# Cross-attention block on 8 cores: one more context range transposed on TensorE, loads reordered, filler products, new orders

## The chip, the cores and the metric

The kernel runs on all 8 cores of one Trainium2 chip (dies: cores 0 to 3 and 4 to 7). Every core handles 4 of the 32 batch items; nothing is exchanged between cores. The time of a run is the device time of its slowest core in microseconds (us). Engines: PE is TensorE (PEld its weight loads), DVE VectorE, ACT ScalarE, POOL GpSimd; SP only issues DMAs here.

## The reference

Two layers over `x` (32 x 56 x 256) and a context (32 x 1500 x 128):

```
# layer 0
memory_proj = context @ W_mem ;  scores = x . memory_proj / 16 ;  attn = softmax(scores)      # no mask
ctx0 = attn @ memory_proj ; gate = sigmoid([x, ctx0] @ W_gate + b_gate)
x = rmsnorm(x + gate * ctx0) * norm_w
# layer 1
q = layernorm(x) @ Wq / 8 ;  k, v = split(context @ Wkv)        # 16 heads of 64
attn = softmax(where(mask, q.k, most negative float))           # mask true only in a tail of each item's keys
x = x + tanh(attn_gate) * (attn @ v) @ Wo
x = x + tanh(ff_gate) * gelu(layernorm(x) @ W1) @ W2
```

## The kernel before

A core's 4 items form two halves, h = 0 and h = 1, of 2 items each; the 56 rows of an item are padded to 64, so that a half is 128 rows. Layer 0 absorbs `W_mem` into the query and works on the raw context. The 1500 keys are cut into 3 ranges (c = 0, 1, 2) of 500 keys, each loaded transposed (`ctxT[h][c]`, 500 KB) for the scores. For the weighted sum the context is also needed with the keys on partitions ("natural"). For half 0, range 0 is turned from `ctxT` by 8 TensorE transposes (`context_T`, L1101), copied out of PSUM by ACT (L400) and DVE (L697); ranges 1 and 2 are loaded (`load_natural`, 512 KB each). For half 1 all natural ranges are loaded (`load_ctx`, 768 KB each, two of them).

The program of each engine is an order written out by hand, with semaphores between the engines:

- **Front part** (before `fast()`). PE: `warm_up` (L1077), `queries0`, for half 0 `scores0` (L1113), `probs0_T` (L1120, transposes of the exponentials), `contexts0` (L1139), then `gate_weights` (L1094), `gate_rows` (L1152), `gate_bias`, `gate_z`, `gate_m` (L1168). Then come the scores of half 1 (`scores0(1, c)`, L1113), `rows1(0)` (L1172, transposes of the normalised rows), `queries1(0, ...)` (L1186, the 1024 query columns), `absorb(0, ...)` (L1200) and `probs0_T(1, ...)`. From the end of `gate_m(0)` a chain leads over DVE to `rows1(0)`: `gated`, `fused`, `scaled`, `spread` (ends in the moments, L767), `maxima0(1, 0)` and `maxima0(1, 1)` (L688, each waits for its scores), `hat(0)` (L772); POOL makes the two reciprocal roots meanwhile (`stats`, L321 to L329); `rms(0)` (L778) and `rows_in(0)` on DVE (L782) and ACT (L443) give `lnT`, for which `queries1` waits.
- **Fast part** (`fast()`, from the first L1214 on): layer 1 as 28 tiles of 128 query rows by 375 keys. Per tile: `score_tile` (L1214 to L1216, three products), `masked` (DVE, L801), `exp_tile` (ACT, L466), `reciprocal` and `normalise` (DVE), `probs_T` (PE, L1227), `probs_hi` (ACT, L475), `probs_lo` (DVE, L818), and per group of tiles `attend` (PE, L1242 to L1244) and `outputs_in` (ACT). A score tile waits until the DVE has read the tile before last. Half 1's `contexts0`, gate, rows and queries are woven in between, and at the end values, output projection and feed forward.
- **POOL**: `context_lo(h)` (L303, two SBUF inputs, waits for ACT's `context_hi(h)`, L387), `values_lo(h)` (L309, waits for ACT's `values_hi(h)`, L396), `stats`, four `mask_bias` (L314), in the order `context_lo(0)`, `values_lo(0)`, `stats(0)`, `context_lo(1)`, `mask_bias` x4, `values_lo(1)`, `stats(1)`.
- **SP** issues all loads in one queue, in the order of the calls below; the last 4 loads wait for other engines.

`pack1` is 384 KB, `mrow` 6 KB, `pack2` (`gate_w`) 256 KB, `pack3` (`rows`) 773 KB, the two halves of `wq` 512 KB each, `wkT` and `wv` 512 KB each, the mask tail 188 KB.

Of the kernel before, what the change touches and what calls it, by code (L numbers as in the profile page):

```python
# [6 lines left out]
KP = 125  # L7
# [4 lines left out]
def xattn_kernel(nc, xt_wmem, gate_w, rows, bias_row, ctxt_in, nat_in_d, ctx_in, mask, mask_tail, wq_in_d, wkt_in_d, wv_in_d, wo_in_d, w1_in_d,  # L12
# [9 lines left out]
    DT = D // 128  # L22
# [24 lines left out]
    with ExitStack() as stack:  # L47
# [8 lines left out]
        def sem(name):  # L56
# [9 lines left out]
        pack3 = sb("pack3", [128, DT * D + D + HALVES * D + D + NVEC])  # L66
        wgx = pack3[:, 0:DT * D].rearrange("p (t n) -> p t n", t=DT)
        wmT = pack3[:, DT * D:DT * D + D]
        rows3 = pack3[:, DT * D + D:]
# [7 lines left out]
        wq = sb("wq", [128, DT, H * DH])  # L77
        w1 = wq
# [79 lines left out]
        NATB = (3, 4)  # L158
# [8 lines left out]
        mrow_in, pack1_in, pack2_in, pack3_in, bias_in = [  # L167
            sem(n) for n in ("mrow_in", "pack1_in", "pack2_in", "pack3_in", "bias_in")]
# [11 lines left out]
        pe_nat, nat_T = [[sem(f"{n}{j}") for j in range(J)] for n in ("pe_nat", "nat_T")]  # L180
        nat_in = [sem(f"nat_in{c}") for c in (1, 2)]
# [54 lines left out]
        def _(sp):  # L236
# [9 lines left out]
            def load_natural(c):  # L246
                load(ctx0[:, c].rearrange("p j t e -> p (j t e)"), nat_in_d[c - 1], nat_in[c - 1])

            def load_wq(k):
                cols = slice(4 * 128 * k, 4 * 128 * (k + 1))  # L250
                load(wq[:, :, cols], wq_in_d[:, :, cols], wq_in[k])
# [127 lines left out]
        def _(act):  # L379
# [9 lines left out]
            def values_hi(h):  # L389
                if h:  # L390
                    for j in range(J):
                        act.wait_ge(ctx_in_s[j], 16)
                else:
                    act.wait_ge(nat_in[1], 16)
# [3 lines left out]
            def context_in(j):  # L398
                act.wait_ge(pe_nat[j], 1)
                nc.scalar.activation(ctx0[0:KP, 0, j].rearrange("p t e -> p (t e)"), ps[0:KP, NATB[j], :],  # L400
                                     ACT.Copy).then_inc(nat_T[j], 1)
# [25 lines left out]
            def gates_tanh():  # L427
                act.wait_ge(pack3_in, 16)
# [17 lines left out]
            def rows_in(h):  # L446
                act.wait_ge(pe_hatT, h + 1)
# [91 lines left out]
            def fast():  # L539
                exp_tile(0)  # L540
                exp_tile(1)
                probs_hi(0)
                probs_hi(1)
                exp_tile(2)
                exp_tile(3)
                exp_tile(4)
                probs_hi(2)
                gate(1)
                exp_tile(5)
                probs_hi(3)  # L550
                squares(1)
                probs_hi(4)
                exp_tile(6)
                outputs_in(0)
                exp_tile(7)
                exp_tile(8)
                outputs_in(1)
                exp_tile(9)
                rows_in(1)
                probs_hi(5)  # L560
                exp_tile(10)
                exp_tile(11)
                queries_in(1, 0)
                queries_in(1, 1)
                probs_hi(6)
                probs_hi(7)
                probs_hi(8)
                queries_hi(1, 0, 0)
                queries_hi(1, 0, 1)
                outputs_in(2)  # L570
                probs_hi(9)
                exp_tile(12)
                queries_hi(1, 1, 0)
                queries_hi(1, 1, 1)
                exp_tile(13)
                outputs_in(3)
                probs_hi(10)
                probs_hi(11)
                exp_tile(14)
                probs_hi(12)  # L580
                probs_hi(13)
                exp_tile(15)
                outputs_in(4)
                exp_tile(16)
                probs_hi(14)
                outputs_in(5)
                probs_hi(15)
                exp_tile(17)
# [481 lines left out]
        def _(pe):  # L1070
# [53 lines left out]
            def contexts0(h, c):  # L1124
# [8 lines left out]
                else:  # L1133
                    for j in range(J):
                        pe.wait_ge(nat_T[j], 1)
# [455 lines left out]
```

## Time and profile before

| | |
|---|---|
| runs shown, us | 134.25, 122.63, 122.75 (median 122.75) |
| the profiled execution, us | 122.95 |
| its spans by core 0 to 7, us | 121.1, 120.6, 120.7, 119.6, 120.2, 121.0, 119.1, 120.4 |
| its clock by core | 0.972 on six, 0.971 on core 6, 1.000 on core 3 |
| busy, core 0 | PE 108.9 us (90%), DVE 68.6, ACT 59.5, POOL 19.5 |
| chain that ended last | PE 73%, DMA 15%, SPq 6% |
| DMA | 13.04 MB, mean 108 GB/s over the span, 241 to 358 GB/s from 3 to 36 us |

The span goes from a core's first instruction to its last; the execution's time is 1.85 us above the span of its slowest core (122.95 against 121.1). The granted clock is a share of TensorE's full 2.4 GHz; 0.50 is 1.2 GHz. PE's busy time is modelled and matmuls overlap, so that 100% busy says that there was no gap, not that each matmul was quick.

### The profile page before, as it was taken

The page shows a single profiled execution, that of the slowest core. Times are in us where ns is not written, and L with a number is a line of the kernel's source. Part 1 is how long each engine was busy: PE and PEld are TensorE (multiplying, and loading weights), DVE is VectorE, ACT ScalarE, POOL GpSimd, SP SyncE. Part 2 cuts the span into 40 slices and gives each one's busy share as a digit, 9 for nine tenths or more (in the row PEclk, how much of TensorE's full clock was granted, in tenths as well). Part 3 has the DMA queues.
Part 4 walks back from the last instruction along what each step waited for, and adds up shares of the span by engine and source line. Part 5 has one row for each costly group of instructions (what it writes and reads, how often), then busy time and mean ns, then how long its engine had stood idle before and what let it go on. Part 6 is the DMA issues. An engine that isn't in the chain of part 4 may idle for free.

```text
span 121.0 us, 2294 instructions; the slowest of 8 cores (119.1 to 121.1 us)
## 1 busy us (share of the span) xinstructions
PE 108.9 (90%) x802; PEld 92.7 (77%) x802; DVE 68.6 (57%) x211; ACT 59.5 (49%) x149; POOL 19.5 (16%) x32
## 2 busy tenths in 40 slices
PE   6969989254999999979999999999999999999990
PEld 6734755011899787979999999999999888999960
DVE  0097751741215678798977899896997341311100
ACT  4008411104457537568756886977886335312200
POOL 3001360321994600005000000000000020020000
PEclk9999999995599999999999999999999999999999
DMA  4989999999981004500009000000000000000011
GB/s 117 241 262 311 317 313 306 284 358 331 281 298 56 5 0 135 211 0 0 5 0 338 8 0 5 3 0 0 5 0 0 3 0 5 0 3 0 3 51 51
DMA packets 3594, 13.04 MB, mean 108 GB/s; under 512 B 373, under 2 KB 762, under 8 KB 3194
## 3 DMA queue, kind: packets, MB, share of 16 engines
q1 hardware_dynamic: 3578, 12.85, 33.1%
q8 instruction: 8, 0.13, 0.4%
q14 instruction: 8, 0.07, 0.2%
HBM read 12.58 MB, written 0.26 MB: 106 GB/s over the span
## 4 chain that ended last, share of the span: by engine, by line
PE 73%; DMA 15%; SPq 6%; issue 3%; DVE 0%
DMA ctxT<-in_ctxt 15%; PE ps L1227 8%; PE ps L1186 7%; SPq L238 6%; PE ps L1266 6%; PE ps L1282 6%; PE ps L1291 6%; PE ps L1242 5%; PE ps L1214 5%; PE ps L1243 4%; PE ps L1244 4%; PE ps L1215 4%; PE ps L1216 4%; PE ps L1200 3%; PE ps L1258 3%
## 5 line engine op out<-in xcount | busy, mean ns | idle before, releaser
L466 ACT ACTIVATE ctxT<-ctxT,cmin 128x375 f32<-128x375 f32 x28 | 16.9, 605 | 4.0 <-DVE cmin L801 4.0
L801 DVE CUSTOM_DVE_ANT_0 ctxT<-ps,mbias 128x375 f32<-128x375 f32 x28 | 14.8, 541 | 4.2 <-PE ps L1216 4.1
L818 DVE TENSOR_TENSOR pT_lo<-ps,pT_hi 125x384 fp32r<-125x384 f32 x28 | 14.9, 550 | 4.0 <-ACT pT_hi L475 4.0
L475 ACT ACTIVATE pT_hi<-ps 125x384 fp32r<-125x384 f32 x28 | 13.0, 489 | 5.2 <-PE ps L1227 5.2
L1227 PE MATMUL ps<-ident,ctxT 128*125 128x128 f32 x84 | 12.7, 273 | 0.0
L1242 PE MATMUL ps<-pT_hi,cn_hi 125*128 125x256 f32 (+1 forms) x36 | 11.8, 329 | 0.9 <-issue 0.9
L1113 PE MATMUL ps<-ctxT,q0T 128*64 128x500 f32 x24 | 7.2, 681 | 5.3 <-issue 4.2
L1227 PEld LDWEIGHTS ps<-ident,ctxT 128*125 128x125 f32 x84 | 11.7, 187 | 0.2 <-issue 0.2
L812 DVE TENSOR_SCALAR ctxT<-ctxT,rsum 128x375 f32<-128x375 f32 x28 | 11.6, 414 | 0.6
L1214 PE MATMUL ps<-cT_hi,q_hi 128*128 128x376 f32 x28 | 11.0, 393 | 0.0
L1243 PE MATMUL ps<-pT_lo,cn_hi 125*128 125x256 f32 (+1 forms) x36 | 10.8, 300 | 0.0
L1244 PE MATMUL ps<-pT_hi,cn_lo 125*128 125x256 f32 (+1 forms) x36 | 10.8, 299 | 0.0
L1186 PEld LDWEIGHTS ps<-lnT,wq 128*128 128x128 f32 x64 | 8.6, 221 | 1.7 <-issue 1.6
L1215 PE MATMUL ps<-cT_lo,q_hi 128*128 128x376 f32 x28 | 9.3, 334 | 0.0
L1216 PE MATMUL ps<-cT_hi,q_lo 128*128 128x376 f32 x28 | 9.3, 334 | 0.0
L1186 PE MATMUL ps<-lnT,wq 128*128 128x112 f32 x64 | 9.0, 307 | 0.0
L1266 PE MATMUL ps<-wo,vT 128*128 128x256 f32 x32 | 8.3, 383 | 0.0
L480 ACT ACTIVATE oT<-ps 128x256 f32<-128x256 f32 (+1 forms) x12 | 5.0, 421 | 6.5 <-PE ps L1244 6.3
L334 POOL TENSOR_SCALAR small<-mv 128x1 f32<-128x1 f32 x2 | 0.5, 228 | 48.2 <-DVE mv L767 48.2
L1242 PEld LDWEIGHTS ps<-pT_hi,cn_hi 125*128 125x128 f32 x36 | 6.8, 188 | 1.6 <-issue 1.0
L1282 PEld LDWEIGHTS ps<-ffT,wq 128*128 128x128 f32 x64 | 7.5, 192 | 0.3
L1282 PE MATMUL ps<-ffT,wq 128*128 128x112 f32 x64 | 7.6, 274 | 0.0
(121 smaller groups left out, 198.7 us busy)
## 6 DMA issues: line engine op xcount, KB each, us to landing
ctxT<-in_ctxt SPq DMA_DIRECT2D x6, 500.0 KB, 10.4
ctx<-in_ctx SPq DMA_DIRECT2D x2, 768.0 KB, 19.2
ctx<-in_nat SPq DMA_DIRECT2D x2, 512.0 KB, 10.8
wq<-in_wq SPq DMA_DIRECT2D x2, 512.0 KB, 16.2
ctxT<-in_w SPq DMA_DIRECT2D x1, 1024.0 KB, 8.2
wo<-in_wo SPq DMA_DIRECT2D x1, 1024.0 KB, 6.2
wq<-in_w SPq DMA_DIRECT2D x1, 1024.0 KB, 5.8
pack<-in_rows SPq DMA_DIRECT2D x1, 773.0 KB, 12.8
```

What stands on the lines that cost most here:

```text
L466: nc.scalar.activation(v, v, ACT.Exp, bias=cmin[:, n:n + 1], scale=-1.0, accum_out=sums[:, n:n + 1]).then_inc(a_exp, 1)
L801: v.tensor_tensor_reduce(out=sc[:, n % RING, :], in0=ps[:, SB[n % 2], ODD:ODD + CH], in1=mbias[:, b, :], scale=-1.0, scalar=-NEG, op0=ALU. ...
L818: v.tensor_tensor(pT_lo[0:KP, u % 2, :, cols], transposed(n), pT_hi[0:KP, u % 2, :, cols].bitcast(fp32), ALU.subtract).then_inc(v_pT, 1)
L1186: ins = mm(ps[:, QB[h][k], i * T:(i + 1) * T], wq[:, t, hp * 128:(hp + 1) * 128], lnT[:, t, :], start=(t == 0), stop=(t == DT - 1))
L1214: mm(bank, q_hi[:, b, cols], cT_hi[:, b, :], start=True, stop=False)
L1215: mm(bank, q_hi[:, b, cols], cT_lo[:, b, :], start=False, stop=False)
L1227: ins = tr(ps[0:KP, TBANK + n % TB, t * 128:(t + 1) * 128], sc[:, n % RING, t * KP:(t + 1) * KP], ident[:, :])
L1242: mm(ps[:, OB, 0:w], cn_hi[0:KP, b, t, :], hi, start=(t == 0), stop=False)
L1243: mm(ps[:, OB, 0:w], cn_hi[0:KP, b, t, :], lo, start=False, stop=False)
L1244: ins = mm(ps[:, OB, 0:w], cn_lo[0:KP, b, t, :], hi, start=False, stop=(t == KT - 1))
L1266: ins = mm(ps[:, ATTB[h], 0:D], vT[:, h, j].rearrange("p j s -> p (j s)"), wo[:, j, :], start=(j == 0), stop=(j == HP - 1))
L1282: ins = mm(ps[:, W1B[h][k], i * T:(i + 1) * T], w1[:, t, f * 128:(f + 1) * 128], ffT[:, t, :], start=(t == 0), stop=(t == DT - 1))
```

## The change

- `context_T` and `context_in` take a range: half 0's natural range 1 is turned on PE as well (8 more transposes, in `NATB` banks 5 and 7), and copied out of PSUM by ACT (item 0) and DVE (item 1). Only natural range 2 is still loaded; the load of range 1 is gone.
- `pack3` holds only `gate_x` (384 KB) now; the rows, norm weights and vectors come as a load of their own, `rows3` (389 KB), behind `ctxT[1][0]`. `fused`, `gates_tanh` and ACT's `rows_in` wait for it.
- The halves of `wq` lie contiguous in HBM and SBUF. The order of the loads was `ctxT[1][0]`, `wq` 0, `ctxT[1][1]`, `wq` 1, `ctxT[1][2]`; it is `ctxT[1][0]`, `rows3`, `ctxT[1][1]`, `wq` 0, `ctxT[1][2]`, `wq` 1.
- `filler(n)` on PE: n fp32 products of 128 x 128 on a constant tile into bank 2, whose result nobody reads: 5 before `rows1(0)`, 2 behind it, 2 behind `scores0(1, 2)`.
- New orders on PE, ACT and DVE, in the front part and in `fast()`. ACT's `context_hi(1)` now stands ahead of `rows_in(0)`; DVE's `queries_lo(0, 1, 1)` moves into `fast()`.

```diff
-        NATB = (3, 4)
+        NATB = ((3, 4), (5, 7))
...
-            load_natural(1)
-            load_natural(2)
+            load_natural()
             load(pack2[:, :], gate_w, pack2_in)
-            load(pack3[:, :], rows, pack3_in)
+            load(pack3[:, :], gate_x, pack3_in)
             load(bgate[0:1, :], bias_row, bias_in)
             load_ctxT(1, 0)
+            load(rows3[:, :], rows, rows_in_s)
+            load_ctxT(1, 1)
             load_wq(0)
-            load_ctxT(1, 1)
+            load_ctxT(1, 2)
             load_wq(1)
-            load_ctxT(1, 2)
...
             squares(0)
+            context_hi(1)
             rows_in(0)
-            context_hi(1)
...
+            def filler(n):
+
+                for _ in range(n):
+                    mm(ps[:, 2, 0:128], warm[:, :], warm[:, :], start=True, stop=True)
...
+            def context_T(c, j):
                 pe.wait_ge(p_const, 1)
-                pe.wait_ge(ctxT_in[0][0], 16)
+                pe.wait_ge(ctxT_in[0][c], 16)
                 for t in range(4):
-                    ins = tr(ps[0:KP, NATB[j], t * 128:(t + 1) * 128], ctxT[:, 0, 0, j, t * KP:(t + 1) * KP],
+                    ins = tr(ps[0:KP, NATB[c][j], t * 128:(t + 1) * 128], ctxT[:, 0, c, j, t * KP:(t + 1) * KP],
                              ident[:, :])
...
             scores0(0, 0)
-            context_T(0)
-            context_T(1)
+            context_T(0, 0)
+            context_T(0, 1)
             scores0(0, 1)
+            context_T(1, 1)
             probs0_T(0, 0)
             any_general()
+            context_T(1, 0)
             scores0(0, 2)
+            probs0_T(0, 1)
             contexts0(0, 0)
-            probs0_T(0, 1)
+            contexts0(0, 1)
             probs0_T(0, 2)
-            contexts0(0, 1)
...
             scores0(1, 1)
+            filler(5)
             rows1(0)
+            filler(2)
             scores0(1, 2)
+            filler(2)
             queries1(0, 0, 0)
```

In `fast()` (ACT, DVE, PE) only the order of the calls changes, for instance at its start on PE:

```diff
                 score_tile(0)
                 contexts0(1, 0)
                 score_tile(1)
+                score_tile(2)
                 contexts0(1, 1)
-                score_tile(2)
+                score_tile(3)
                 contexts0(1, 2)
                 probs_T(0)
+                gate_rows(1)
                 probs_T(1)
```

**First place: PE, from the second scores of half 0 to the gate** (L1113 / L1122 scores, L1101 / L1110 turning the context, L1120 / L1129 turning probabilities, L1139 / L1150 contexts). Before:

```order
L1113 MATMUL ps<-ctxT,q0T 64x500 x2
L1120 MATMUL ps<-ident,p 125x128 x4
L1089 MATMUL ps<-one,flags 1x1
L1113 MATMUL ps<-ctxT,q0T 64x500 x2
L1139 MATMUL ps<-ctx,p0T 64x128 x8
L1120 MATMUL ps<-ident,p 125x128 x8
L1139 MATMUL ps<-ctx,p0T 64x128 x8
L1094 MATMUL ps<-pack 128x256 x2
```

and in the changed program:

```order
L1122 MATMUL ps<-ctxT,q0T 64x500 x2
L1110 MATMUL ps<-ident,ctxT 125x128 x4
L1129 MATMUL ps<-ident,p 125x128 x4
L1097 MATMUL ps<-one,flags 1x1
L1110 MATMUL ps<-ident,ctxT 125x128 x4
L1122 MATMUL ps<-ctxT,q0T 64x500 x2
L1129 MATMUL ps<-ident,p 125x128 x4
L1150 MATMUL ps<-ctx,p0T 64x128 x16
L1129 MATMUL ps<-ident,p 125x128 x4
L1103 MATMUL ps<-pack 128x256 x2
```

Eight transposes have come in ahead of the third scores of half 0, and the contexts of ranges 0 and 1 stand together.

**Second place: PE, from the first scores of half 1 to the queries** (L1085 is the filler, L1172 / L1183 the row transposes, L1186 / L1196 the queries). Before:

```order
L1113 MATMUL ps<-ctxT,q0T 64x500 x4
L1172 MATMUL ps<-ident,ya 128x128 x2
L1113 MATMUL ps<-ctxT,q0T 64x500 x2
L1186 MATMUL ps<-lnT,wq 128x112 x16
L1200 MATMUL ps<-qT,wkT 128x112 x16
```

and in the changed program:

```order
L1122 MATMUL ps<-ctxT,q0T 64x500 x4
L1085 MATMUL ps<-yd 128x128 x5
L1183 MATMUL ps<-ident,ya 128x128 x2
L1085 MATMUL ps<-yd 128x128 x2
L1122 MATMUL ps<-ctxT,q0T 64x500 x2
L1085 MATMUL ps<-yd 128x128 x2
L1196 MATMUL ps<-lnT,wq 128x112 x16
L1210 MATMUL ps<-qT,wkT 128x112 x16
```

The useful work is the same in the same order; the fillers stand in three places between. An fp32 product here is two rows of the trace.

## Rows read from the trace of the kernel before

**Rows 1.** Spans and mean granted TensorE clock by core.

```profile
core 0: 121.1 us, clock 0.972
core 2: 120.7 us, clock 0.972
core 3: 119.6 us, clock 1.000
```

**Rows 2.** Windows, core 0: engines' busy us (instructions), clock, DMA share, GB/s.

```profile
27.40:31.00 3.60, 2.00 (x5) 0.46 (x5) 0.42 (x2) 1.27 (x2) 1.16 (x1) 0.50 0.97 314
57.00:110.00 53.00, 53.00 (x422) 49.50 (x421) 36.38 (x118) 33.50 (x87) 1.59 (x4) 1.00 0.07 21
```

**Rows 3.** Chain that ended last, core 0: start us, us, what.

```profile
21.49 0.99 PE ps L1113 x4
22.48 2.04 issue
24.51 1.07 PE ps L1113 x4
...
26.67 0.69 PE ps L1172 x2
...
29.00 1.93 PE ps L1113 x4
30.93 4.87 PE ps L1186 x32
...
39.28 0.17 PE ps L1214
...
51.37 0.88 issue
```

**Rows 4.** The same chain on core 3, 24 to 38 us.

```profile
24.49 0.45 PE ps L1168 x2
...
28.64 0.44 PE ps L1172 x2
29.08 0.99 PE ps L1113 x4
30.07 3.75 PE ps L1186 x32
...
37.30 0.17 PE ps L1214
```

**Rows 5.** The same chain on core 2, 21 to 39 us.

```profile
21.71 0.99 PE ps L1113 x4
...
38.50 0.17 PE ps L1214
```

**Rows 6.** Timeline, core 0: start, us, instruction, [idle before <- what ended it].

```profile
1.05 3.36 PE L1077 MATMUL ps<-yd 128*128 128x128 f32 x14 [1.05 <-DVE yd L1027]
...
8.76 1.14 PE L1101 MATMUL ps<-ident,ctxT 128*125 128x128 f32 x8
...
18.54 0.20 ACT L429 ACTIVATE gates<-pack 128x2 f32<-128x2 f32 x1 [2.46 <-DMA pack<-in_rows]
...
28.93 0.83 ACT L387 ACTIVATE cT_hi<-ctxT 128x752 fp32r<-128x752 f32 x1 [1.09 <-DMA ctxT<-in_ctxt]
```

**Rows 7.** Timeline, core 3, 8 to 30 us.

```profile
8.40 1.93 PE L1113 MATMUL ps<-ctxT,q0T 128*64 128x500 f32 x4 [2.23 <-DMA ctxT<-in_ctxt]
...
26.91 0.18 DVE L767 BATCH_NORM_AGGREGATE mv<-bst 128x2 f32<-128x6 f32 x1
...
29.03 0.35 DVE L778 TENSOR_SCALAR x<-x,small 128x256 f32<-128x256 f32 x1 [0.44 <-POOL small L329]
```

**Rows 8.** Timeline, core 3, 18 to 21 us.

```profile
18.35 1.86 POOL L309 TENSOR_TENSOR cn_lo<-ctx,cn_hi 125x768 fp32r<-125x768 f32 x1 [3.00 <-ACT cn_hi L396]
18.37 1.86 DVE L721 TENSOR_SCALAR v<-w,rsum 128x3 f32<-128x3 f32 x1
...
20.88 1.09 PE L1139 MATMUL ps<-ctx,p0T 125*64 125x128 f32 x16 [0.61 <-DVE p0T L706]
```

More of the change, by code:

```diff
@@ L866, in general_path @@
             def general_path():
+                queries_lo(0, 1, 1)
                 probs0_in(1, 2)
@@ L892, in fast @@
                 masked(0)
+                queries_lo(0, 1, 1)
+                probs0_in(1, 2)
                 masked(1)
-                probs0_in(1, 2)
+                masked(2)
                 reciprocal(0)
@@ L897, in fast @@
                 reciprocal(1)
+                masked(3)
                 normalise(1)
                 contexts0_in()
-                masked(2)
+                reciprocal(2)
+                normalise(2)
                 probs_lo(0)
+                reciprocal(3)
                 contexts0_T_in(1)
                 probs_lo(1)
-                reciprocal(2)
-                masked(3)
+                probs_lo(2)
+                normalise(3)
+                gated(1)
                 masked(4)
-                normalise(2)
-                reciprocal(3)
+                fused(1)
+                probs_lo(3)
+                scaled(1)
                 masked(5)
-                normalise(3)
+                spread(1)
+                masked(6)
+                masked(7)
                 reciprocal(4)
-                normalise(4)
-                gated(1)
-                fused(1)
-                scaled(1)
-                probs_lo(2)
-                masked(6)
-                probs_lo(3)
-                probs_lo(4)
-                masked(7)
-                spread(1)
+                hat(1)
                 masked(8)
                 masked(9)
+                rows_in(1)
+                normalise(4)
+                masked(10)
+                masked(11)
                 reciprocal(5)
-                hat(1)
+                rms(1)
                 normalise(5)
                 reciprocal(6)
-                rows_in(1)
-                masked(10)
-                masked(11)
                 normalise(6)
@@ L936, in fast @@
                 reciprocal(9)
+                probs_lo(4)
                 normalise(9)
+                masked(12)
                 reciprocal(10)
+                normalise(10)
                 probs_lo(5)
-                normalise(10)
                 reciprocal(11)
                 normalise(11)
-                rms(1)
+                queries_lo(1, 0, 0)
+                reciprocal(12)
+                queries_lo(1, 0, 1)
+                masked(13)
                 probs_lo(6)
@@ L1009, in fast @@
                 normalise(25)
+                probs_lo(22)
+                probs_lo(23)
                 reciprocal(26)
@@ L1451, in fast @@
                 attention_out(0, 3)
+                attend(11)
                 values(1, 0)
-                attend(11)
+                values(1, 1)
                 pe.wait_ge(v_pT, TILES - 2)
                 attention_out(1, 0)
-                values(1, 1)
                 attention_out(1, 1)
@@ L1584 @@
                            kind="ExternalInput").ap()
-            for name in ("xt_wmem", "gate_w", "rows", "bias", "ctxt", "nat", "ctx", "mask", "tail", "wq", "wkt", "wv", "wo", "w1", "w2")]
+            for name in ("xt_wmem", "gate_w", "gate_x", "rows", "bias", "ctxt", "nat", "ctx", "mask", "tail", "wq", "wkt", "wv", "wo", "w1", "w2")]
     args.append(nc.dram_tensor("out_rows", (2, 128, D), mybir.dt.float32, kind="ExternalOutput").ap())
```

307 lines of the change are left out of this document (151 added, 156 removed).

## The prediction, made before the changed kernel ran

> **What bounds the kernel now.** I read the spans by core first [rows 1]. Core 0 is the slowest with 121.1 us; core 3 alone kept the full clock (1.000) and needed 119.6. In the windows of core 0 [rows 2] the reader is to see two things: from 57 to 110 us PE has no gap at all (53.00 of 53.00 us), and from 27.4 to 31 us it is busy for 2.00 of 3.60 us at a granted clock of 0.50, 1.2 GHz. So the fast part is bound by PE's own work, and time can only be found ahead of it. The chain of waits on core 0 [rows 3] shows where. I call C the end of `gate_m(0)`; it is 21.49 here. The first scores of half 1 run, PE then stands for 2.04 us until `ctxT[1][1]` is there at 24.51, again until `rows1(0)` at 26.67, and once more until `ctxT[1][2]` at 29.00. After these three gaps the last scores take 1.93 us instead of 0.99 to 1.07 and the queries 4.87. The fast part starts at 39.28.
>
> Core 3 is the comparison that the change asks for [rows 4]: there C came late, at 24.94 (24.49 + 0.45), and the loads were there when they were wanted. `rows1(0)` started at C + 3.70, the last scores took 0.99, the queries started at 30.07 = C + 5.13 and took 3.75, and the fast part started 7.23 later, at 37.30. It started 2 us before core 0 although C was 3.45 us later.
>
> **The loads.** By the sizes of the calls, 6468 KB had to land up to and with `ctxT[1][2]`, now 5444: 512 KB less by the natural range, 512 less because `wq` 1 moves behind it. `ctxT[1][1]` has 5456 before and 4432 now. The rows' load has 3943 before, 3932 now, so what waits for it waits as long. Rows 6 give the pace: 3943 KB at 18.54, 6468 at 28.9, so 2525 KB in 10.4 us or 243 KB/us; the window's 314 GB/s [rows 2] is 307 KB/us. 1024 KB less are 4.2 us by the one and 3.3 by the other. `ctxT[1][2]` lands at 24.7 to 25.6 and `ctxT[1][1]` at about 21. `wq` 1 has 5968 KB before, 5956 now, and stays the same; it is wanted 2 us into the queries, `wq` 0 (4944 KB, so about 23) at their start. Every later load comes 512 KB earlier.
>
> **The turned range.** PE gets 8 transposes more. Eight took 1.14 us [rows 6]. They stand ahead of the third scores of half 0, from which the chain over the maximum, the exponentials and the contexts leads to C, and PE has next to no gap there, so all of it is on the path. The DVE copy out of PSUM now stands ahead of the one that `contexts0(0, 0)` needs; by following the order I take 0.1 for it. Together 1.25; bounds 0.5, if part of it falls into PE's waits for DVE, and 2.3, if the eight ran at half the clock. ACT's copy lies in its waits. C becomes 22.74 on core 0. The landing of range 2 comes earlier and is not what ends a wait.
>
> **From C to the fast part.** Nothing of the DVE chain changes but the order of two maxima, and the data are there: both scores follow C at once (needed 23.8, landed about 21), and the last ones at C + 4.6 = 27.3 (landed 25.6 at the latest). ACT does `context_hi(1)`, 0.83 us [rows 6], ahead of `rows_in(0)`; it must start by C + 4.15 - 0.83 = 26.1, half a microsecond after the later landing. So I take core 3's distances: C + 5.13 to the queries, 7.23 more to the fast part. The fillers: a query row is 3.75 / 32 = 0.117 us [rows 4], a filler is two rows, 0.23. Five of them (1.2 us) lie in the gap between the scores' end at C + 2.06 and `rows1(0)` at C + 3.70, at no cost; if that gap closed they would cost 1.2. The other four are on PE's path: 0.94. That they could cost nothing is the lower bound (PE then waits for `lnT`), 4 x 0.48 = 1.9 the upper, from 14 warm-up rows in 3.36 us [rows 6]. With them the gap ahead of `rows1(0)` is 0.5 us, where core 3 had 1.6 and kept its clock; core 0 had 2.04, 1.1 and 1.6 us in a row and lost it.
>
> Core 0: 22.74 + 5.13 + 0.94 + 7.23 = 36.04, 3.24 us earlier than 39.28. Core 2 [rows 5]: C 21.71 + 1.25 = 22.96, fast part at 36.26 instead of 38.50.
>
> **The fast part.** The same instructions in a new order, with PE as the bound. The one gap on core 0 is 0.88 us at 51.37, ahead of `attend(0)`, which waits for DVE's `probs_lo(2)`. In the new order three `probs_lo` come well before it and that gap should go. In return score tiles 6 to 11 now follow one another with only `rows1(1)` between, each waiting for DVE to read the tile before last, with the moments, `hat(1)` and `rows_in(1)` in DVE's way. I give back half: -0.4 us, between -0.9 and +0.9. `queries_lo(0, 1, 1)` moves behind the first `masked`, wanted only by tile 3. Later DVE has slack (36.38 busy of 53 us) [rows 2], and the tail keeps its order of dependence; both at zero, covered by PE's work.
>
> **The sum.** From the fast part's start to the end core 0 took 81.8 us (121.1 - 39.28), core 2 82.2 (120.7 - 38.50). Core 0: 36.04 + 81.8 - 0.4 = 117.4. Core 2: 36.26 + 82.2 - 0.4 = 118.1, then the slowest. The profiled execution lies 1.85 above its span, so 119.9; I say 120.0. That is 2.95 us below the profiled execution's 122.95, which itself lies 0.2 above the median of 122.75; against the median 2.2%.
>
> **A: as summed.** The waits for `ctxT` go, the clock stays: 120.0, own range 119.0 to 120.9, chance 0.50.
>
> **B: a core that starts at half the clock becomes the slowest.** On core 3 the first scores waited 2.23 us for their load and took 1.93 [rows 7], twice as long as later ones. That made its C late. Today this costs nothing, since the loads are late anyway; once the loads do not bind, C does. There the transposes add 1.14. One loss goes: at 18.37 a DVE operation on 3 values per partition took 1.86 us beside POOL's `values_lo(0)`, and PE waited 0.61 for what followed [rows 8]; in the new order the sums follow the maximum directly and come ahead of POOL's start. C = 25.5, fast part at 25.5 + 13.30 = 38.8, and with core 3's 82.3 us behind it (119.6 - 37.30) less 0.4, 120.7, so 122.6. One core of eight did this in the one execution seen. Chance 0.26.
>
> **C: the new orders stall PE.** Two or three more gaps like the one of 0.88 add 1.8 to 2.6 us: 121.7 to 122.5. For it: nothing in the trace shows the new order. Against it: DVE's slack. Chance 0.11.
>
> **D: the load comes no earlier.** `context_hi(1)` at 28.93 holds up `rows_in(0)`, so that `lnT` is ready at 30.2; scores 1.93 from 29.0 and two fillers 0.96 give 31.9, queries 4.87, 3.48 more: 40.25, and 123.5. The change would then only have added work. Against it stand 1024 KB. Chance 0.04.
>
> **E: slower, by POOL.** With `ctxT[1][2]` early, POOL's `context_lo(1)` is ready as soon as `stats(0)` ends. On core 3 `rms(0)` started at 29.03, 1.94 us after the moments were done at 27.09 [rows 7], right behind POOL's last root. If `context_lo(1)` gets in first, about 1.86 us like its sibling [rows 8], `rms(0)` and DVE's `rows_in(0)` stand behind it: lnT at C + 6.7, 0.6 us lost, 120.6 and no more. It is worse if `hat(0)` has not started by then, that is if `scores0(1, 1)` starts after about C + 2, 24.7 on core 0: `rows1(0)` at C + 6.4, the clock lost, then 0.69 + 0.96 + 1.93 + 0.96 + 4.87 + 3.48 to C + 19.3, and 125.9. Before, these scores started at 24.51, with 1024 KB more ahead. Chance 0.05. The Trainium skill (SBUF — State Buffer, Who interferes with whom) states that a VectorE operation which uses both port pairs, or has two SBUF inputs, and a GpSimd operation exclude each other, and whichever starts first holds the ports to its end; rows 8 agree with 1.86 us on both.
>
> **F: the fillers don't hold the clock.** Scores +0.94, four fillers +1.0, queries +1.12: 3.06 us, 123.0. Chance 0.04.
>
> **How the numbers follow.** About 2% is what a measurement of this kernel can tell from no change; faster means below 120.3. Four fifths of A lie there: 0.40. The rest of A, B, C, D and F lie within 2%: 0.55. E: 0.05. The likeliest case gives 120.0. The range goes down to A's 119.0 and up to 122.9, which takes in B and C and leaves out E, most of D and half of F.
>
> **What would show it.** On core 0: no wait of PE for `ctxT[1][1]` and `ctxT[1][2]`, a granted clock of 1.00 from 24 us on, queries in 3.7 to 3.8 us, C at about 22.7, the fast part at about 36 and PE without a gap over 0.5 us in it. Wrong would be: C later than 24, first scores of 1.9 us on the slowest core (B), gaps ahead of L1224 in the fast part (C), `cT_hi` for half 1 after 27 us (D), a DVE `hat` or `rms` of about 2 us (E), queries of nearly 5 us (F).

## The result and the profile after

The changed kernel takes 121.16 us (median of 4 runs, 120.25 to 121.59), the kernel before 123.66 in the same session (4 runs, 122.63 to 134.25). The ratio is 0.986, interval 0.9813 to 0.9907: 0.9 to 1.9% faster, a gain, but below the 2% at which the prediction would have called it faster. Executions in which a whole die runs slower, as the one of 134.25, count in the medians and are left out of every ratio. The profiled execution took 120.98 us. The forecast was 120.0, range 119.0 to 122.9.

Spans and mean granted clock by core, changed kernel, against [rows 1]:

```profile
core 0: 115.7 us, clock 0.998
core 1: 118.1 us, clock 0.986
core 6: 119.2 us, clock 0.971
```

Core 0 is 5.4 us faster than before, and that is not the result: core 6 sets the time, 3.5 us behind core 0. In the four executions the fastest core needed 115.4 to 115.7 us, the slowest 119.2, 118.4, 119.8 and 119.5. Before, all eight lay within 119.1 and 121.1.

The chain that ended last, share of the span by engine, page of the changed kernel (before: PE 73%, DMA 15%, SPq 6%):

```profile
PE 87%; DMA 5%; DVE 4%; issue 1%; SPq 1%; DVEq 0%
```

The same chain on core 0, against [rows 3]: start us, us, what. L1179 is the last product of `gate_m(0)` (its end is C), L1183 `rows1(0)`, L1122 the last scores of half 1, L1196 the queries, L1224 the fast part:

```profile
20.62 0.45 PE ps L1179 x2
...
24.82 0.44 PE ps L1183 x2
...
25.70 0.99 PE ps L1122 x4
...
27.47 3.80 PE ps L1196 x32
...
34.74 0.17 PE ps L1224
```

and two windows of core 0 (columns as in [rows 2]):

```profile
27.40:31.00 3.60, 3.53 (x32) 3.56 (x32) 0.92 (x4) 2.54 (x7) 3.44 (x3) 1.00 1.01 323
57.00:110.00 53.00, 53.00 (x414) 50.15 (x413) 32.95 (x102) 31.52 (x80) 1.59 (x4) 1.00 0.05 19
```

No wait for `ctxT[1][1]` or `ctxT[1][2]` is left, the granted clock is 1.00 instead of 0.50 where the queries begin, and they take 3.80 us instead of 4.87. The fast part is still without a gap.

Core 6 had its trouble 20 us earlier. PE on core 6 (timeline; L1122 scores, L1110 transposes of the context), and the clock there in a window:

```profile
7.95 1.94 PE L1122 MATMUL ps<-ctxT,q0T 128*64 128x500 f32 x4 [2.33 <-DMA ctxT<-in_ctxt]
9.81 2.07 PE L1110 MATMUL ps<-ident,ctxT 128*125 128x128 f32 x8
11.81 1.94 PE L1122 MATMUL ps<-ctxT,q0T 128*64 128x500 f32 x4
```

```profile
8.00:11.00 3.00, 3.00 (x9) 1.43 (x10) 1.01 (x5) 0.00 (x0) 0.00 (x0) 0.50 0.99 307
```

PE stood for 2.33 us until its first 500 KB of context were there, and what followed until about 14 us ran at 1.2 GHz: scores 1.94 us where core 0 needs 1.06. Of the 3.62 us between the two cores, 0.72 is the later load (first scores at 7.95 against 7.23) and 2.90 the slow stretch: from the first scores to C it is 16.74 us on core 6 and 13.84 on core 0. The rest of core 6's chain is core 0's, 3.62 us later:

```profile
24.24 0.45 PE ps L1179 x2
...
31.09 3.80 PE ps L1196 x32
...
38.36 0.17 PE ps L1224
```

The third thing to see is a collision on core 0 (timeline; L779 is `rms(0)`, L302 `context_lo(1)`, L783 `rows_in(0)`):

```profile
25.14 1.77 POOL L302 TENSOR_TENSOR cT_lo<-ctxT,cT_hi 128x752 fp32r<-128x752 f32 x1
25.20 1.86 DVE L779 TENSOR_SCALAR x<-x,small 128x256 f32<-128x256 f32 x1 [0.44 <-POOL small L328]
...
26.99 0.38 DVE L783 TENSOR_SCALAR lnT<-ps,rows 128x112 f32<-128x112 f32 x1
```

`rms(0)` took 0.35 us before [rows 7]. POOL's own operation starts 0.06 us ahead of it and holds it for 1.5 us. All eight cores of this execution show it. `context_lo(1)` was ready because its load had landed at 23.28 (the start of `context_hi(1)`), where the prediction had 24.7 to 25.6.

### The profile page after: what moved, and what is told of

Same layout as the page of the kernel before. It is cut to its first block, busy times and chain, and to the rows that moved or that the text cites. A ratio compares the mean times of both kernels' runs of the same rounds, so it can differ in the third digit from the quotient of the medians.

```text
span 119.2 us, 2357 instructions; the slowest of 8 cores (115.6 to 119.2 us)
## 1 busy us (share of the span) xinstructions
PE 111.1 (93%) x828; PEld 95.2 (80%) x828; DVE 71.3 (60%) x212; ACT 60.2 (51%) x150; POOL 19.4 (16%) x32
## 4 chain that ended last, share of the span: by engine, by line
PE 87%; DMA 5%; DVE 4%; issue 1%; SPq 1%; DVEq 0%
PE ps L1237 8%; PE ps L1196 6%; PE ps L1276 6%; PE ps L1292 6%; PE ps L1301 6%; DMA ctxT<-in_ctxt 5%; PE ps L1150 5%; PE ps L1122 5%; PE ps L1224 5%; PE ps L1252 4%; PE ps L1253 4%; PE ps L1254 4%; PE ps L1226 4%; PE ps L1225 4%; PE ps L1210 3%; PE ps L1268 3%
## 5 line engine op out<-in xcount | busy, mean ns | idle before, releaser
L1237 PE MATMUL ps<-ident,ctxT 128*125 128x128 f32 x84 | 13.3, 277 | 0.0
L1224 PE MATMUL ps<-cT_hi,q_hi 128*128 128x376 f32 x28 | 10.7, 382 | 0.5 <-DVE cmin L802 0.3
L1122 PE MATMUL ps<-ctxT,q0T 128*64 128x500 f32 x24 | 7.9, 755 | 2.3 <-DMA ctxT<-in_ctxt 2.3
L1196 PE MATMUL ps<-lnT,wq 128*128 128x112 f32 x64 | 7.7, 275 | 0.1
L1196 PEld LDWEIGHTS ps<-lnT,wq 128*128 128x128 f32 x64 | 7.4, 192 | 0.3 <-issue 0.3
L1301 PE MATMUL ps<-ctxT,vT 128*128 128x256 f32 x32 | 7.4, 380 | 0.0
```

The source lines that it names most:

```text
L1196: ins = mm(ps[:, QB[h][k], i * T:(i + 1) * T], wq[:, k, t, i * 128:(i + 1) * 128], lnT[:, t, :], start=(t == 0), stop=(t == DT - 1))
L1224: mm(bank, q_hi[:, b, cols], cT_hi[:, b, :], start=True, stop=False)
L1237: ins = tr(ps[0:KP, TBANK + n % TB, t * 128:(t + 1) * 128], sc[:, n % RING, t * KP:(t + 1) * KP], ident[:, :])
L1301: ins = mm(ps[:, YB[h], 0:D], h1T[:, h, f].rearrange("p j s -> p (j s)"), w2[:, f, :], start=(f == 0), stop=(f == FT - 1))
```

## The experiments

C is always the end of `gate_m(0)`, the tail the time from the first L1224 of that kernel to the end of the core's span. All ratios are to the kernel before, with their 95% interval.

**x0_after**: the changed kernel, once more.

> The changed kernel again, as the base for the others on this chip. Theory W: on most cores the fast part starts at about 35 us and the span is 115.5 to 116.5; one to three cores lose the full clock while they wait for the first scores' load, their first scores take 1.6 to 1.9 us instead of 1.06, and they end at 117 to 119.5; the slowest of them is the time, 120.3 to 121.6. Rival: the late cores are always the same ones and late for another reason (their loads land late).

Measured: 120.29 us (119.85 to 122.09), ratio 0.9804 (0.9729 to 0.988). Spans of 114.9 to 118.0; cores 1, 2 and 3 had early scores of 1.94, 1.32 and 1.45, 1.85 us, and are the slowest three. So it is not core 6 that is slow, but whichever cores lose the clock that time. Core 0 shows the collision's condition: its load landed at 24.27, POOL's operation came 0.20 us behind `rms(0)`, which took 0.35, and its fast part starts at C + 13.30, not 13.67.

**x1_gap6**: six fillers where PE waits for the first context.

```diff
             queries0()
+            filler(6)
             scores0(0, 0)
```

> Six more filler products on PE between queries0 and the first scores, where PE waits 1.8 to 2.3 us for the first load of the context. Theory W (the idle time there costs the clock): no core shows first scores over 1.1 us, all spans are 115.5 to 117, the time is 117.5 to 118.5, 2% below the changed kernel. Rival (which cores fall is a matter of when the load lands, and fillers only delay): fillers run at half the clock on some cores, 2.9 us instead of 1.4, and the first scores start up to 1.5 us later: 121 to 122.

Measured: 119.11 us (118.44 to 119.79), ratio 0.9684 (0.9585 to 0.9782). PE on its core 1 (timeline; L1085 the filler):

```profile
4.94 1.50 PE L1085 MATMUL ps<-yd 128*128 128x128 f32 x12
8.51 1.06 PE L1122 MATMUL ps<-ctxT,q0T 128*64 128x500 f32 x4 [2.07 <-DMA ctxT<-in_ctxt]
```

The load is as late as on core 6 above and PE still stands for 2.07 us behind the fillers, but the scores take 1.06. Seven cores ran them at 1.06. Core 7 is the slowest with 118.0, and there the fillers themselves ran at about half pace, so that the first scores stood behind them until 9.55 and took 1.24:

```profile
6.86 2.77 PE L1085 MATMUL ps<-yd 128*128 128x128 f32 x12
```

This is the rival of the expectation, on one core of eight, and the expected 117.5 to 118.5 us was missed. The medians put the price of case B of the prediction at about 1.2 us (against x0_after); the two intervals overlap slightly.

**x2_nofill**: the changed kernel with its nine fillers taken out.

```diff
             scores0(1, 1)
-            filler(5)
             rows1(0)
-            filler(2)
             scores0(1, 2)
-            filler(2)
             queries1(0, 0, 0)
```

> The changed kernel without its nine filler products. If they hold the clock in the stretch from 22 to 28 us: windows with a granted clock of 0.5 there, scores of half 1 and queries up to 2.5 us longer on some cores, 121 to 123. If the loads coming earlier is what holds it: the clock stays, four fillers less on PE's path, queries start 0.9 us earlier, each core's span about 0.9 below the changed kernel's, the time about 120.

Measured: 123.15 us (122.39 to 124.77), ratio 1.0016 (0.9971 to 1.0061): all of the gain is gone. The timeline of core 4 (L1196 queries):

```profile
28.70 0.44 PE L1183 MATMUL ps<-ident,ya 128*128 128x128 f32 x2 [1.93 <-DVE ya L773]
29.02 1.77 POOL L302 TENSOR_TENSOR cT_lo<-ctxT,cT_hi 128x752 fp32r<-128x752 f32 x1
...
29.09 1.85 DVE L779 TENSOR_SCALAR x<-x,small 128x256 f32<-128x256 f32 x1 [0.45 <-POOL small L328]
30.86 0.38 DVE L783 TENSOR_SCALAR lnT<-ps,rows 128x112 f32<-128x112 f32 x1
...
31.35 5.42 PE L1196 MATMUL ps<-lnT,wq 128*128 128x112 f32 x32 [1.22 <-DVE lnT L783]
```

and a window of core 0:

```profile
28.00:31.00 3.00, 3.00 (x16) 3.00 (x15) 0.16 (x1) 1.43 (x4) 2.84 (x3) 0.50 1.00 335
```

Two gaps (1.93 us ahead of `rows1(0)`, 1.22 ahead of the queries, the second made by the collision), then 1.2 GHz and queries of 5.4 to 6.9 us on every core. The loads come as early as in the changed kernel, and without the fillers nothing of the gain is left.

**x3_oldfast**: the changed front part with the old orders of `fast()` on PE, ACT and DVE (and `queries_lo(0, 1, 1)` ahead of it again).

> The changed front part with the old orders of the fast part on PE, ACT and DVE. From the first score tile to the end the changed kernel needs 80.8 to 81.0 us, the old one 81.8 to 82.8. If the new orders give that: spans 1.0 to 1.4 us above the changed kernel's on every core, 122.0 to 122.8. If it comes from the front part (loads out of the way earlier): spans as in the changed kernel.

Measured: 122.16 us (120.59 to 137.5), ratio 0.9922 (0.9873 to 0.9971). Fast parts start at 34.6 to 35.8 on the six cores that kept the clock, as in the changed kernel, but the tails are 81.5 to 81.9 us instead of 80.7 to 81.0. The old gap is back in the chain of core 0, here ahead of `attend(0)`; it was 0.88 us at 51.37 before [rows 3]:

```profile
46.85 0.92 issue
```

So the new fast orders give 0.9 us, and this gap is nearly all of it. The medians of x3 and x0 differ by 1.87 us; the rest is not in the tails, and no run explains it.

**x4_loadnat**: the changed kernel with natural range 1 loaded again and its 8 transposes and 2 copies gone.

```diff
-            load_natural()
+            load_natural(1)
+            load_natural(2)
...
             scores0(0, 1)
-            context_T(1, 1)
             probs0_T(0, 0)
             any_general()
-            context_T(1, 0)
             scores0(0, 2)
```

> The changed kernel with natural range 1 loaded again and its eight transposes gone. If the 512 KB matter: the scores of half 1 wait for their load again on some cores (ctxT[1][1] and [1][2] 1.6 to 2.1 us later), the gate starts later by the later load, 121.5 to 122.5. If the reordered loads alone free PE: C comes 0.3 to 1.1 us earlier, spans as in the changed kernel or up to 1 us less, 119.5 to 120.5.

Measured: 121.51 us (121.07 to 121.77), ratio 0.9899 (0.9843 to 0.9955). Four cores had spans of 114.2 to 116.1, the fastest better than any of the changed kernel, though two of them waited for `ctxT[1][1]` again (0.56 and 0.78 us); two others lost the clock early and took 119.7 and 119.4. Its interval overlaps that of the changed kernel, so this run alone doesn't price the turned range. Its PE rows do (core 2; L1120 scores):

```profile
6.60 1.06 PE L1120 MATMUL ps<-ctxT,q0T 128*64 128x500 f32 x4 [0.97 <-DMA ctxT<-in_ctxt]
...
8.75 1.06 PE L1120 MATMUL ps<-ctxT,q0T 128*64 128x500 f32 x4
...
10.48 1.06 PE L1120 MATMUL ps<-ctxT,q0T 128*64 128x500 f32 x4
```

From the first to the third scores it is 3.88 us here, 3.79 on core 3 of this run, and 4.86 in the changed kernel (7.23 to 12.09 on its core 0). The turned range puts 1.0 to 1.1 us on PE's path. From the third scores to C it is 8.98 to 8.99 us on every core of the changed kernel. Here it is 8.99 on cores 1 and 7, 9.07 to 9.46 on three others, on core 2 with a wait for the gate's weights, and 10.57 to 10.58 on cores 0, 5 and 6. On those three the DVE operation `v` (3 values per partition) took 1.78 to 1.79 us beside POOL's `values_lo(0)`, the collision of [rows 8]; in the changed kernel it took 0.23 on all eight cores. So nothing of the 1.06 comes back on a core without that collision (core 7: 12.79 us from the first scores to C against 13.84), and with it the loaded range is the dearer one by 0.5.

**x5_wqfirst**: each half of `wq` ahead of `ctxT[1][1]` and `ctxT[1][2]` again, as in the kernel before.

> The changed kernel with the old order of the late loads (query weights 0 ahead of ctxT[1][1], query weights 1 ahead of ctxT[1][2]). 512 KB more stand ahead of each, 1.6 to 2.1 us. If the load order matters: ctxT[1][2] lands at 25 to 27 instead of 23.3, context_hi(1) holds up rows_in(0), lnT and the queries come 1 to 2 us later on most cores, 121.5 to 122.5. If the range alone gave enough room: as the changed kernel, 120.3.

Measured: 120.78 us (119.7 to 121.21), ratio 0.9842 (0.9772 to 0.9913), the same as the changed kernel. The range that is no longer loaded already makes the room; the place of `wq` adds nothing to it that can be measured.

**y1_nofill_wait**: no fillers, and POOL starts `context_lo(1)` only when `rms(0)` is done.

```diff
             def context_lo(h):
+                if h:
+                    pool.wait_ge(v_x1, 1)
                 pool.wait_ge(a_cT, h + 1)
```

(and the fillers out as in x2_nofill)

> The kernel without fillers, in which POOL additionally waits for rms(0) before context_lo(1), so that the 1.86 us operation of DVE beside POOL should be 0.35 again and lnT ready 1.5 us earlier. Without fillers the queries waited 1.22 us for it and then ran at half the clock (up to 6.8 us instead of 3.8). Theory P (this wait is what costs the clock): queries 3.6 to 3.8 us on every core, spans 3 us less than without this edit, the time about 120. Rival (the 1.9 us gap ahead of rows1(0) costs it): only 1.5 us come back, queries stay at 5 to 7 us, 121.5 to 122.5.

Measured: 120.47 us (119.81 to 121.11), ratio 0.9827 (0.975 to 0.9905), 2.7 us less than x2_nofill by the medians, 2.3 by the ratios. With the collision away, the queries start at C + 5.2 to 5.4 instead of C + 6.4, and three of the eight cores keep the clock (3.75 us); the other five take 5.1 to 5.4. Nearly all that the missing fillers cost in x2_nofill comes back by this one wait: the second gap, which the collision makes, did more harm than the first. 1.2 us of it is the wait itself (queries at C + 6.4 instead of C + 5.2), the rest the clock behind it. Without fillers the first gap, 1.9 us ahead of `rows1(0)`, still loses the clock on most cores, not on all.

**y2_gap6_wait5**: six fillers behind `queries0`, POOL's wait, and of the nine late fillers only the five ahead of `rows1(0)`.

> The changed kernel with six fillers in the first gap, POOL waiting for rms(0) before context_lo(1), and of the nine fillers only the five ahead of rows1(0). If PE's path is what is left: queries start 1.0 us after rows1's end instead of 2.2 us, 0.9 to 1.0 us less on every core than with all nine, spans 114.5 to 116.5, the time 117.5 to 118.5. If the four late fillers hold the clock: queries at half the clock on some cores, 119 to 122.

Measured: 117.55 us (117.18 to 117.69), ratio 0.9587 (0.9534 to 0.964), the fastest of all and better than both kernels. Its slowest and fastest core:

```profile
core 0: 115.9 us, clock 0.997
core 4: 114.1 us, clock 1.000
```

The timeline of core 2 (L781 `rms(0)`, L304 `context_lo(1)`):

```profile
25.41 0.35 DVE L781 TENSOR_SCALAR x<-x,small 128x256 f32<-128x256 f32 x1 [0.45 <-POOL small L330]
25.68 0.39 DVE L785 TENSOR_SCALAR lnT<-ps,rows 128x112 f32<-128x112 f32 x1
25.84 1.78 POOL L304 TENSOR_TENSOR cT_lo<-ctxT,cT_hi 128x752 fp32r<-128x752 f32 x1 [0.47 <-DVE x L781]
```

All first scores took 1.06, the queries start at C + 5.17 and take 3.75 on every core, and the fast part starts at C + 12.40. These are core 3's distances before [rows 4], which the prediction had used.

**y4_wait**: the changed kernel with POOL's wait alone.

> The changed kernel with one wait more: POOL's context_lo(1) starts only once DVE's rms(0) is done. Theory (the long rms(0) lies beside PE's scores and fillers, which end 0.14 us before the queries start): rms(0) falls from 1.86 to 0.35 us, the queries start 0.1 to 0.2 us earlier against C, the time falls by 0.1 to 0.3 us, which cannot be told from the changed kernel. Rival (the port costs what the prediction's case E gave it): 0.6 us or more earlier, C + 5.8 instead of C + 6.4 for the queries.

Measured: 120.77 us, four runs of 119.71 to 121.77, for which no interval came out. On its cores that kept the clock the queries start at C + 6.26 and the fast part at C + 13.29, where the changed kernel has 6.40 and 13.67. The collision costs 0.38 us in the changed kernel, between the theory and the rival. The theory had looked at the start of the queries alone (0.14); they also run in 3.56 us instead of 3.80.

**x6_before_wqlate**: the kernel before with one pair of lines of the queue exchanged twice.

```diff
-            load_wq(0)
             load_ctxT(1, 1)
-            load_wq(1)
+            load_wq(0)
             load_ctxT(1, 2)
+            load_wq(1)
```

> The kernel before with ctxT[1][1] and ctxT[1][2] ahead of the halves of wq in the queue, nothing else. Theory (waits for loads go, but without fillers the clock is lost in the DVE chain from C to rows1(0), as in the changed kernel without its fillers): no wait of PE for ctxT[1][1] over 0.5 us, rows1(0) at C + 3.7 to 4.2, queries 5 to 5.7 us, fast part 37 to 38.5 on the slowest core, tail 81.8: 121.0 to 122.5, at most 1.5% faster than before. Rival (the wait was the whole loss): queries 3.75 us, C + 12.4 for the fast part, 34 to 35.5, 119 or less on cores that start at full clock.

Measured: 121.63 us (120.97 to 135.82), ratio 0.9934 (0.9893 to 0.9974). The chain of its core 5 (lines as in the kernel before; C = 20.82 + 0.45 = 21.27):

```profile
20.82 0.45 PE ps L1168 x2
...
24.98 0.44 PE ps L1172 x2
25.41 1.48 PE ps L1113 x4
26.89 4.87 PE ps L1186 x32
```

The data are there, `rows1(0)` is at C + 3.71, and the last scores and queries still run slowly, as the queries do on four of the eight cores (4.87 to 5.38 us). Earlier loads alone give 0.7%: the theory held. `rms(0)` took 0.35 us on all eight cores, here and in z2 below: in the old order ACT's `context_hi(1)` stands behind `rows_in(0)`, so POOL's `context_lo(1)` is not ready in time to collide. The collision comes with the change's new order on ACT. The changed kernel with that one line put back was not run.

**x8_before_fillers**: the kernel before with the changed kernel's nine late fillers and nothing else. The expectation speaks of six more behind `queries0`; these were not in this kernel but in z1_before_gap6_fill below.

> The kernel before, with nothing changed but fillers on PE: six behind queries0 and the 5 + 2 + 2 of the changed kernel. Theory (fillers hold the clock, but before the change PE also stands for ctxT[1][1] and ctxT[1][2], which they do not bring earlier): all cores start with scores of 1.06 us, C at 20.6 to 21.7; the 2 us wait for ctxT[1][1] stays, rows1(0) is at 25.5 to 26.7 plus up to 1.2 for the five fillers, the clock is lost in some cores; fast part 38 to 39.5, tail 81.8, so 121.5 to 123.0, same as before. Rival (fillers alone give it): queries 3.8 us on all cores, fast part below 37, 120.5 or less.

Measured: 121.72 us (121.45 to 123.39), ratio 0.9927 (0.9889 to 0.9964). Four cores ran their first scores in 1.76 to 1.94 us, against the expectation, for want of the six. Core 0 had run its first scores at full pace (1.06), stood 2.72 us for the data, and ran the scores behind that wait in 1.91 (L1118 scores, L1082 fillers, L1177 `rows1(0)`):

```profile
22.29 2.72 issue
25.01 1.91 PE ps L1118 x4
26.92 2.08 PE ps L1082 x10
29.00 0.22 PE ps L1177 x2
```

**z1_before_gap6_fill**: the same with the six early fillers too.

> The kernel before with six fillers behind queries0 and the 5 + 2 + 2 of the changed kernel, nothing else (x8_before_fillers had the nine late ones only). Theory (fillers cannot bring ctxT[1][1] and ctxT[1][2], which set rows1(0) and the last scores): no core has first scores over 1.3 us, C at 20.5 to 22.5, but rows1(0) at 26.5 to 29 on every core, as on the warm cores of x8_before_fillers (26.6 to 29.0), fast part 36.3 to 38.5, tail 81.6: 120.5 to 121.5 us. Rival (the first clock loss was all that was left): rows1(0) at C + 3.7, fast part at C + 13.3, 35 to 36 on the slowest core, 119.3 or less.

Measured: 121.17 us (120.64 to 122.32), ratio 0.9882 (0.9733 to 1.0031). All first scores 1.06, all clocks 0.986 to 1.000, and `rows1(0)` at 25.9 to 27.4. Its slowest core, 3:

```profile
23.06 1.48 issue
...
27.58 1.72 issue
```

Both waits of [rows 3] are there, for `ctxT[1][1]` and `ctxT[1][2]`, with the clock held. Fillers alone (1.2%, interval up to no gain) can't be told from earlier loads alone (0.7%).

**z2_before_wqlate_gap6_5**: the kernel before, with x6's order of the queue, six early fillers and five ahead of `rows1(0)`; no turned range, no new orders, no wait of POOL.

> The kernel before with ctxT[1][1] and ctxT[1][2] ahead of the halves of wq in the queue, six fillers behind queries0 and five ahead of rows1(0); natural range 1 is still loaded, all orders are the old ones. Theory (load order and fillers make the front part's whole gain, the turned range none): first scores 1.06 us on all cores, rows1(0) at C + 3.7 to 4.2, queries 3.75 us from C + 5.2, fast part 33.5 to 35.5, tail the old 81.6 to 82.2, which is 0.9 above that of the new orders: 118.0 to 119.0 us. Rival (without the turned range the loads are late): waits for ctxT[1][1] or ctxT[1][2] of over 0.5 us on most cores, 120 or more.

Measured: 119.13 us (118.84 to 119.53), ratio 0.971 (0.9612 to 0.9808), 0.13 above the expected 118.0 to 119.0. Cores 5, 6 and 7 have `rows1(0)` at C + 3.70 and the queries at C + 5.13, at full pace, as here core 5 (C = 21.39):

```profile
25.09 0.44 PE ps L1177 x2
25.53 0.99 PE ps L1118 x4
26.52 3.75 PE ps L1191 x32
```

Core 2 waited 0.70 us ahead of its last scores, core 4 waited 0.57 us for `ctxT[1][1]` and 1.41 for `ctxT[1][2]`, with `rows1(0)` at C + 3.94: the loads are barely in time. Tails are 81.5 to 82.5, the old ones. Earlier loads (x6, 0.7%) and fillers (z1, 1.2%, uncertain by its interval) give 2.9% together. Part of the excess over 1.9% is not their working together: z2 leaves out the four fillers that stand on PE's path in z1, about 0.9 us or 0.7%.

**y5_loadnat_gap6_wait5**: y2_gap6_wait5 with natural range 1 loaded.

> The fastest version so far (117.55 us: six fillers behind queries0, POOL waits for rms(0), only five fillers ahead of rows1(0)), with natural range 1 of half 0 loaded again and its eight transposes and copies gone. Theory (with the clock held, the turned range only costs: from the first scores to C it took 13.84 us with the transposes and 13.1 to 13.3 without): C 0.5 to 0.7 us earlier, queries at C + 5.2, the tail 0.2 to 0.5 longer from the later loads; 117.0 to 117.6, the same or 0.5% faster. Rival (512 KB more bring back the waits for ctxT[1][1] and ctxT[1][2], so the turned range pays): rows1(0) later than C + 4.2 or a wait ahead of the last scores, 118.3 or more.

Measured: 117.81 us (117.61 to 119.44), ratio 0.9623 (0.9519 to 0.9726); y2 has 0.9587 (0.9534 to 0.964). Theory and rival both fall short: the old waits came back on core 5 alone (0.46 us, `rows1(0)` at C + 4.19), and no gain came out that can be measured. The missing transposes are worth what the theory says on two cores: from the first scores to C core 5 takes 12.78 us and core 3 12.8, against 13.84 to 13.85 on six cores of y2. The other six take 14.34 to 14.49. On each of them `v` collides with POOL's `values_lo(0)`, as here on core 0, which costs 1.6 us from the third scores to C (10.58 against 8.99 on core 5):

```profile
15.42 1.85 POOL L311 TENSOR_TENSOR cn_lo<-ctx,cn_hi 125x768 fp32r<-125x768 f32 x1 [0.18 <-ACT cn_hi L398]
15.51 1.79 DVE L724 TENSOR_SCALAR v<-w,rsum 128x3 f32<-128x3 f32 x1
```

In y2 `v` starts 0.06 to 0.07 us ahead of `values_lo(0)` on all eight cores and takes 0.23. So, on this evidence, the turned range pays for its transposes more by where it puts these two operations than by its 512 KB. Whether a wait of POOL ahead of `values_lo(0)` would do the same with the range loaded was not run. The first scores also stood later here (median 8.2 us, against 7.5 in y2); on cores 0, 1, 4 and 7 they stand right behind the six fillers, which took 1.67 to 2.13 us instead of 1.50. Core 3, whose scores began at 6.80, had a span of 113.1, the shortest of all.

## Why the prediction was right and wrong

**Case A as the likeliest (wrong; the step that failed).** The prediction made a core that runs at half the clock from its first scores an exception, because "one core of eight did this in the one execution seen", gave it 0.26, and counted on core 2 as the slowest. The sum for core 2 priced a core that keeps the clock from its first scores on; what was measured is that core 6 lost it there, and sets the time with 119.2 us against core 2's 115.9. So the gain came out at 1.4%, not at the 2.2 to 2.4 that were forecast. The count does not bear the exception out. In the changed kernel's profiled execution four of eight cores (1, 5, 6, 7) lost the clock that early. Over the eleven profiled executions without early fillers (before, after, x0, x2 to x6, x8, y1, y4) 39 of 88 cores had a first or second pair of scores above 1.2 us, and there was at least one in each execution. The kernel ends with its slowest of eight cores, so B is not a rival but the rule. In the five executions with six early fillers (x1, y2, y5, z1, z2) it was one core of 40, and slightly (1.24). That the clock is the cause, and that it can be held, is shown by x1 and y2: with the load as late as on core 6 (8.51 on x1's core 1) it is 13.84 us from there to C.

**The size of B.** Its mechanism was right, its time was not: 122.6 against 120.98. C came at 24.69, not 25.5 (-0.8); from there to the fast part it was 13.67, not 13.30 (+0.4, the collision); the tail was 80.84, not 81.9 (-1.1).

**C, the turned range and the orders (over-sized, terms missing).** The prediction put 1.25 us on C. The transposes are 1.06, as eight should be, and nothing of it comes back as PE time (x4, y5). What comes back is a collision less: `v` ran long beside POOL's `values_lo(0)` on 30 of 56 cores in the seven profiled executions with the range loaded (before, x4, x6, x8, y5, z1, z2), and on none of 72 in the nine with it turned. But C came earlier, at 21.07 on core 0, not at 22.74. Its first scores stood 0.54 us earlier (7.23 against 7.77). Before, it waited for `ctxT[0][1]` until 10.37, which made 0.53 us, and that wait is gone. And the new order on PE shortens the way from the third scores to C from 9.39 to 8.98 us, 0.41 that the prediction had at nothing.

Core 2's C was put at 22.96 and came at 21.36. Of its 1.60 us, 0.28 is the earlier first scores, 0.19 the transposes, 0.41 the order and some 0.73 the collision of [rows 8], which core 2 had too (`v` 1.84 us before, 0.23 after). The prediction takes that loss off in case B and forgets it in the sum for core 2.

**The loads (right, but no gain by themselves).** No core of the changed kernel waits for `ctxT[1][1]` or `ctxT[1][2]`. The prediction's reason was the range and the place of `wq`; x5 shows that with the range gone `wq`'s place is indifferent, z2 that with `wq`'s place changed the range is hardly needed, and y5 that in the fastest version it can stay loaded. Either does. They landed earlier than forecast: `ctxT[1][2]` by 23.28 on core 0, against 24.7 to 25.6.

**The fillers (right).** The five in the gap cost nothing and the other four 0.94 by the forecast; y2 without them starts its fast part 0.89 us earlier against C than y4 with them. They hold the clock over the chain of DVE (x2: without them 2.9 us more than x0; y1: with POOL's wait in their place, 0.2 more, with the clock lost at the queries on five cores). Case F did not occur. What the prediction did not see is that they hold it in one gap and leave the first one open.

**From C to the fast part.** Forecast 13.30, measured 13.67 on core 0: `rows1(0)` at C + 3.75 (3.70 forecast), the queries 3.80 (3.75), the difference is case E.

**Case E (mechanism right, chance wrong).** It had 0.05, and it is in every core of the profiled execution: `rms(0)` 1.86 us beside POOL's 1.77. The prediction's own figures met its condition: `context_hi(1)` done at 25.6 + 0.83 = 26.4 at the latest, `rms(0)` not before C + 4.09 = 26.8. Its own effect on the time, 120.6, was small, and the worse variant did not occur. The price was given as 0.6 and is 0.38 (y4), because the nine fillers end only at 27.33 and cover most of it; without them it makes the gap that loses the clock (x2 against y1, 2.7 us). The Trainium skill (SBUF — State Buffer, Who interferes with whom) says that the pair of ports which VectorE shares with GpSimd is an exclusive lock, held for the whole operation by the one that issues first. The rows agree, 25.14 against 25.20 and 1.86 us for an operation of 0.35, and y2 shows the cure: POOL's operation starts 0.08 us behind `rms(0)`, which takes 0.35 again.

**The fast part (right sign, under-sized).** Forecast -0.4, measured -0.9 (x3), the end of the given range. The gap ahead of `attend(0)` went, and the stall that was feared for tiles 6 to 11 came only to 0.11 us:

```profile
49.89 0.11 issue
```

**The sum.** Core 0 was forecast at 117.4 and took 115.7, three terms (C -1.7, collision +0.4, tail -0.5) off in different directions. The total of 120.0 lay 1 us below the profiled execution: it was made for core 2, which came in at 115.9 us instead of 118.1, and the time was set by core 6, for which B's sum of 122.6 stood. One sum was too high by 2.2, the other too high by 1.6, and the right core was not the likeliest. The range held the time because it took in B; that the total lay within 1 us of the profiled one is luck: core 2's sum was 2.2 us too high, and core 6 lay 3.3 us above core 2.

## What to carry to other kernels

When the time is that of the slowest of eight cores, look for what went wrong on any one core, once: a mishap seen on one core in one execution is to be expected on some core in each. If TensorE waits for a first load or for a chain of another engine and is clock-bound afterwards, put work that nobody reads into the gap, all gaps, and check the time of a known product behind each of them; neither earlier loads nor fillers alone gave over 1.2% here, both together 2.9%, of which 0.7 by leaving out the fillers that stood on PE's path. Fillers are not free either: on seven of 40 cores the six early ones took 1.77 to 2.77 us instead of 1.50, and once (x1) that core set the time. And where POOL has a large operation that becomes ready in the very moment at which DVE waits for POOL's result, make POOL wait for DVE instead: one wait made 2.3 to 2.7 us without fillers and 0.38 with them. Look for every such pair: `v` and `values_lo(0)` were a second one, and it decided what the turned range was worth.

## What the runs showed of the hardware that was not expected

- The recorded clock can miss a slow stretch. Before, core 3 has 1.00 in the window in which its scores took 1.93 us [rows 7]:

```profile
8.00:12.00 4.00, 3.60 (x12) 2.06 (x12) 1.31 (x6) 0.49 (x1) 0.00 (x0) 1.00 0.99 314
```

  The prediction read the mean of 1.000 as "core 3 alone kept the full clock". It had kept it at the queries only. One of the changed kernel's executions has a core with a span of 119.5 us and a mean of 1.000. The time of a known product (1.06 or 1.94 us) is the safer reading.
- How long PE stood does not decide alone. In the changed kernel cores with first waits of 2.33, 2.09 and 1.77 us lost the clock, one with 1.80 us kept it, and behind six fillers one with 2.07 us kept it (x1). Core 7 had slow scores (1.85) after a wait of only 0.52, core 4 quick ones after 0.59. What else decides is not settled by these runs.
- A DVE operation that waits for POOL's result came second to POOL's own next operation by 0.06 to 0.07 us (25.20 against 25.14, 29.09 against 29.02), on all eight cores of the changed kernel's profiled execution. Where POOL's operation became ready 0.2 us later it was the other way round (x0_after, core 0), and where `v` became ready 0.06 us before `values_lo(0)`, DVE's took 0.23 us and not 1.8.
